# Turned score products grouped by pairs of heads in an attention and expert kernel, with other leads between its stages

**Profile.** The page is one execution under the profiler, slowest core; times in us unless marked ns, Lnnn a source line. Parts: engine busy times, 40 slices in busy tenths (PEclk is TensorE's granted clock), DMA queues, the critical chain, the costliest instruction groups (busy, mean ns, idle before and its releaser), DMA issues.

```text
span 423.3 us, 8549 instructions
## 1 busy us (share of the span) xinstructions
PE 402.4 (95%) x2492; PEld 117.7 (28%) x2492; DVE 361.5 (85%) x414; ACT 321.2 (76%) x643; POOL 76.5 (18%) x150
## 2 busy tenths in 40 slices
PE   7989899999999999999999999999999999999996
PEld 6541222222222222222222222222222122344442
DVE  6969989999999999999999999999999855566442
ACT  2473288989989989989899899899898999523332
POOL 3037300500000000000000000000004795910000
PEclk9899899999999999999999999999999999999999
DMA  6295260121002111210210021102107132053310
GB/s 165 68 270 141 89 211 0 17 56 29 23 13 62 24 29 25 46 33 13 56 27 21 11 61 22 28 23 49 33 15 284 28 103 60 12 160 115 97 52 25
DMA packets 28779, 27.49 MB, mean 65 GB/s; under 512 B 4930, under 2 KB 23876, under 8 KB 28628
## 3 DMA queue, kind: packets, MB, share of 16 engines
q1 hardware_dynamic: 28320, 27.01, 23.4%
q10 hardware_dynamic: 436, 0.20, 0.2%
HBM read 16.39 MB, written 9.45 MB: 61 GB/s over the span
## 4 chain that ended last, share of the span: by engine, by line
PE 41%; DVE 28%; issue 16%; ACT 6%; POOL 3%; DMA 2%; SPq 1%; ACTq 1%; DVEq 1%; POOLq 0%
DVE negmax L897 24%; PE ps L1124 12%; PE ps L1076 11%; ACT probs L729 6%; PE ps L1154 5%; PE ps L1147 5%; PE ps L1099 5%; POOL rec L557 1%; DVE xn L826 1%; POOL rec_step L552 1%; POOL rec_step L555 1%; DMA x_sb<-in_L_attn_x_dram 1%; PE ps L1139 1%; PE ps L1027 1%; DMA resid<-sum_rows 1%
## 5 line engine op out<-in xcount | busy, mean ns | idle before, releaser
L897 DVE TENSOR_REDUCE negmax<-ps 128x1 f32<-128x1024 f32 x256 | 300.9, 1219 | 13.2 <-PE ps L1076 10.1
L729 ACT ACTIVATE probs<-ps 128x512 f32<-128x512 f32 x512 | 263.9, 610 | 27.7 <-PE ps L1099 26.8
L1099 PE MATMUL ps<-q_buf,k_buf 50*128 50x512 bf16 x512 | 163.9, 385 | 2.7 <-ACT probs L729 0.3
L1076 PE MATMUL ps<-k_buf,q_buf 48*128 48x512 bf16 x512 | 152.4, 382 | 9.4 <-DVE negmax L897 3.2
L1124 PE MATMUL ps<-probs,v_st 128*9 128x512 f32 x1024 | 133.9, 595 | 0.7 <-ACT o_sb L718 0.7
L1076 PEld LDWEIGHTS ps<-k_buf,q_buf 48*128 48x128 bf16 x512 | 35.0, 94 | 160.2 <-DVE negmax L897 148.2
L1099 PEld LDWEIGHTS ps<-q_buf,k_buf 50*128 50x128 bf16 x512 | 39.8, 93 | 51.8 <-ACT probs L729 44.8
L607 POOL TENSOR_TENSOR mparts<-negmax,zeros 128x8 bf16<-128x8 f32 x32 | 6.5, 203 | 257.0 <-DVE negmax L897 257.0
L923 DVE TENSOR_TENSOR probs<-probs,gate_b 128x512 f32<-128x512 f32 x32 | 24.9, 782 | 24.7 <-ACT probs L711 24.7
L711 ACT ACTIVATE probs<-ps 128x512 f32<-128x512 f32 x32 | 19.1, 597 | 35.3 <-PE ps L1147 35.2
L1147 PE MATMUL ps<-h_t,w_sb 128*128 128x512 f32 x64 | 32.7, 595 | 0.2 <-ACT probs L729 0.2
(11 more groups left out here) (103 smaller groups left out, 180.2 us busy)
## 6 DMA issues: line engine op xcount, KB each, us to landing
w_sb<-in_L_ffn_w_dram SPq DMA_DIRECT2D x16, 256.0 KB, 2.8
q_buf<-q_rows SPq DMA_DIRECT2D x32, 96.0 KB, 2.1
k_buf<-k_rows SPq DMA_DIRECT2D x16, 192.0 KB, 3.2
gate_b<-gate_rows SPq DMA_DIRECT2D x1, 2048.0 KB, 7.1
q_rows<-split SPq DMA_DIRECT2D x3, 384.0 KB, 3.3
v_st<-v_all SPq DMA_DIRECT2D x8, 144.0 KB, 2.2
x_sb<-in_L_attn_x_dram SPq DMA_DIRECT2D x4, 256.0 KB, 4.4
q_buf<-mrow_sb SPq DMA_DIRECT2D x64, 2.0 KB
```

Source lines behind the costliest of these rows:

```text
L729: ac.activation(probs[:, kt % PRING, col_head(i, q, p), :], ps[:, ring_bank(i, q, "exp", p), :], ACT.Exp, scale=SCALE).then_inc(s["exp_don ...
L897: v.tensor_reduce(negmax[:, pair, par, t:t + 1], row_scores[m % 2].rearrange("p a k -> p (a k)"), AX.X, ALU.max, negate=True).then_inc(s[" ...
L1076: mm = pe.matmul(row_scores[m % 2][:, a, :], q_buf[buf][rows, pair, t * P:(t + 1) * P], k_buf[buf // 2][rows, pair, a * 512:(a + 1) * 512] ...
L1099: pe.matmul(ps[:, ring_bank(i, q, "exp", p), :], k_buf[buf // 2][rows, pair, kt * P:(kt + 1) * P], q_buf[buf][rows, pair, :], start=True, ...
```

**Starting point.**

| what | value |
|---|---|
| time, median of 3 runs | 426.54 us (425.96 to 426.68) |
| the profiled execution: its own time, its span | 425.1 us, 423.3 us |
| busy: TensorE, VectorE, ScalarE, GpSimd | 402.4 (95%), 361.5 (85%), 321.2 (76%), 76.5 us (18%) |
| row maxima, L897, 256 times | 300.9 us, 1219 ns each |
| exponentials, L729, 512 times | 263.9 us, 610 ns each |
| issue of one transfer of maxima (L372), median of 64 | 637 ns |
| issue to landing of rows of q, median | 2.1 us |
| first expert product (L1147) starts at | 360.22 us |

**Task.**

```python
# x (2, 1024, 128); 16 heads of 8 channels; 8 experts, 2 per token
mod = (silu(c) @ wmod).reshape(2, 6, 1, 128)
sa, ca, ga, sb, cb, gb = (mod[:, k] for k in range(6))   # ga, gb: sign kept, size at least 0.25
h = layernorm(x) * (1 + ca) + sa
q, k, v = heads(h @ w_q.T), heads(h @ w_k.T), heads(h @ w_v.T)
weights = softmax(einsum('bqhd,bkhd->bhqk', q, k) * 8 ** -0.5)
x = x + ga * (concat(einsum('bhqk,bkhd->bqhd', weights, v)) @ w_o.T)
h = layernorm(x) * (1 + cb) + sb
hf = h.reshape(-1, 128)          # row tok takes part for tok < 512 only
ys[tok] = sum over its 2 experts e: w[tok, e] * (gelu(hf[tok] @ w1[e]) @ w2[e])
x = x + gb * (ys + bias)
```

**Change tried.** The four turned tiles of a step now belong to two key tiles of one pair of heads instead of one key tile of four heads: the first four steps of a unit use the first pair, the last four the second, so that the second pair's maxima are waited for at the fifth step. The heads of a group are laid out accordingly. The weights of the values are 18 columns wide instead of 9, with zeros and ones so placed that a product's row group sums either head of a pair; sums and results come in two parts (odd and even key tiles), which GpSimd adds, so that a division has 13 operations instead of 11. `LEAD_COL` and `LEAD_VALUE` go from 11 and 9 to 15 and 13, `LEAD_ACC` from 2 to 6; `LEAD_MA`, `LEAD_MB` and `LEAD_ROW` stay at 17, 13 and 22. The accumulator is copied in two halves, one exponential apart. The turned gates, the turned output weights and the biased tokens move from the filling into the drain, with the copies on VectorE instead of ScalarE, and the three later divisions all stand behind the second norm on GpSimd.

```diff
-    VC = HD + 1
+    VC = 2 * HD + 2
+    HKT = KT // 2
+    DIV = 13
...
-    COL_HEADS = [1, 3, 0, 2]
-    TAIL_HEADS = [1, 0, 3, 2]
+    COL_PLACE = [(1, 0), (1, 1), (0, 0), (0, 1)]
+    TAIL_PLACE = [(1, 0), (0, 0), (1, 1), (0, 1)]
...
-        HEADS_IN = {1: (0, 1), 2 * KT: (2,), 3 * KT: (3,)}
-        DIVIDE = {4: (0, 0, 1), 5: (0, 1, 3), 6: (0, 3, 4), KT: (0, 4, 6), KT + 1: (0, 6, 8), KT + 2: (0, 8, 10),
-                  KT + 3: (0, 10, 11), TAIL + 1: (1, 0, 11), 2 * KT + 1: (2, 0, 11)}
-        TAIL_PIECES = {TAIL + 1: ("proj", 0), TAIL + 7: ("norm", 0), TAIL + 8: ("proj", 1),
-                       TAIL + 10: ("ff1", 0), TAIL + 12: ("expert", 0)}
+        HEADS_IN = {0: (0, 1), TAIL + 2: (2,), 2 * KT + 4: (3,)}
+        LATE = (None, 3, 3, 5)
+        DIVIDE = {2: (0, 0, 2), 4: (0, 2, 4), 5: (0, 4, 6), 6: (0, 6, 7), KT: (0, 7, 9), KT + 1: (0, 9, 11),
+                  KT + 2: (0, 11, 13)}
+        TAIL_PIECES = {TAIL: ("gates", 0), TAIL + 1: ("proj", 0), TAIL + 5: ("norm", 0),
+                       TAIL + 6: ("ff1", 0), TAIL + 8: ("expert", 0)}
...
+        def group_of(par, odd):
+            return 2 * (1 - par) + odd
...
         def load_k(eng, buf, g):
             for par in range(2):
-                src = k_rows.rearrange("(g r two) w n -> g two w r n", r=2, two=2)[g, par]
+                src = k_rows.rearrange("(g two r) w n -> g two w r n", r=2, two=2)[g, par]
...
         def send_output(eng, u_next, half, g):
 
-            eng.wait_ge(s["acc_copied"], u_next)
-            for j in range(QH):
-                rows = slice(j * HD, (j + 1) * HD)
-                at = j * (P // QH)
-                eng.dma_start(raw_rows[half, g][rows, :], o_sb[at:at + HD, :]).then_inc(s["o_sent"], 16)
-                sums = o_sb[at + HD:at + VC, :].rearrange("p (o n) -> p o n", o=1).to_broadcast([1, HD, CH])
-                eng.dma_start(sum_rows[half, g][rows, :].rearrange("(o d) n -> o d n", o=1), sums).then_inc(s["o_summed"], 16)
+            eng.wait_ge(s["acc_copied"], 2 * u_next)
+            for par, odd in COL_PLACE:
+                rows = slice(par * 2 * HD, (par + 1) * 2 * HD)
+                at = group_of(par, odd) * (P // QH)
+                eng.dma_start(raw_rows[odd, half, g][rows, :], o_sb[at:at + 2 * HD, :]).then_inc(s["o_sent"], 16)
+                sums = o_sb[at + 2 * HD:at + VC, :].rearrange("p (o n) -> p o n", o=1).to_broadcast([2, HD, CH])
+                eng.dma_start(sum_rows[odd, half, g][rows, :].rearrange("(o d) n -> o d n", o=2), sums).then_inc(s["o_summed"], 16)
 
         def load_heads(eng, n):
 
             b, half = n // HALVES, n % HALVES
             groups = slice(b * (G // B), (b + 1) * (G // B))
-            eng.dma_start(heads_t[:, n, :], raw_rows[half, groups].rearrange("g r n -> (g r) n")).then_inc(hd_in[n], 16)
-            eng.dma_start(resid[:, n, :], sum_rows[half, groups].rearrange("g r n -> (g r) n")).then_inc(hd_in[n], 16)
+            for odd in range(2):
+                for sums, rows in ((0, raw_rows), (1, sum_rows)):
+                    dst = odd_part[:, n, sums, :] if odd else (resid if sums else heads_t)[:, n, :]
+                    eng.dma_start(dst, rows[odd, half, groups].rearrange("g r n -> (g r) n")).then_inc(hd_in[n], 16)
...
-                if type(i) is int and i > 0 and q == KT // 2:
-                    sp.wait_ge(s["gate_spilled"], 16)
-                    sp.dma_start(gate_b[:, :, :], gate_rows.rearrange("(o e) t -> o e t", o=1).to_broadcast([P, E, FT])).then_inc(s["gate_b_in"], 16)
-                if type(i) is int and i > 0 and q == TAIL + 1:
-                    for n in range(2):
-                        sp.dma_start(w1_sb[n][:, :], w1_v[:, n, :]).then_inc(s[f"w1_in{n}"], 16)
-                        sp.dma_start(w2_sb[n][:, :, :], w2_v[:, n, :, :]).then_inc(s[f"w2_in{n}"], 16)
                 if start_of(i, q, LEAD_MA):
                     u, t, _ = stream(i, q, LEAD_MA)
                     send_max_rows(sp, u + 1, t, 0)
                 if start_of(i, q, LEAD_MB):
                     u, t, _ = stream(i, q, LEAD_MB)
                     send_max_rows(sp, u + 1, t, 1)
+                if type(i) is int and i > 0 and q == TAIL + 1:
+                    for n in range(2):
+                        sp.dma_start(w1_sb[n][:, :], w1_v[:, n, :]).then_inc(s[f"w1_in{n}"], 16)
+                    sp.wait_ge(s["gate_t_sb"], 1)
+                    sp.dma_start(gate_rows[:, :], gate_t[:, :]).then_inc(s["gate_spilled"], 16)
+                    for n in range(2):
+                        sp.dma_start(w2_sb[n][:, :, :], w2_v[:, n, :, :]).then_inc(s[f"w2_in{n}"], 16)
+                    sp.wait_ge(s["gate_spilled"], 16)
+                    sp.dma_start(gate_b[:, :, :], gate_rows.rearrange("(o e) t -> o e t", o=1).to_broadcast([P, E, FT])).then_inc(s["gate_b_in"], 16)
                 if start_of(i, q, LEAD_ACC):
                     u, t, _ = stream(i, q, LEAD_ACC)
                     send_output(sp, u + 1, t % 2, i * 2 + (q + LEAD_ACC) // KT // 2)
...
                 for k in range(a, b):
                     if n or k:
-                        pool.wait_ge(s["rec_ops"], n * 11 + k)
+                        pool.wait_ge(s["rec_ops"], n * DIV + k)
                     if k == 0:
-                        pool.wait_ge(hd_in[n], 32)
+                        pool.wait_ge(hd_in[n], 64)
+                        pool.tensor_tensor(sums, sums, odd_part[:, n, 1, :], ALU.add).then_inc(s["rec_ops"], 1)
+                    elif k == 1:
                         pool.tensor_scalar(bits, sums.bitcast(I32), -1, RECIP_BITS, ALU.mult, ALU.add).then_inc(s["rec_ops"], 1)
-                    elif k == 10:
+                    elif k == 11:
+                        pool.tensor_tensor(heads_t[:, n, :], heads_t[:, n, :], odd_part[:, n, 0, :], ALU.add).then_inc(s["rec_ops"], 1)
+                    elif k == 12:
                         pool.tensor_tensor(heads_t[:, n, :], heads_t[:, n, :], rec[:, :], ALU.mult).then_inc(s["rec_ops"], 1)
-                    elif k % 3 == 1:
+                    elif k % 3 == 2:
                         pool.tensor_tensor(rec_step[:, :], sums, rec[:, :], ALU.mult).then_inc(s["rec_ops"], 1)
-                    elif k % 3 == 2:
+                    elif k % 3 == 0:
...
+            pool.wait_ge(s["h2_made"], 1)
+            pool.wait_ge(s["gbb_tok_made"], 1)
+            pool.wait_ge(s["xn_made"], NT)
+            for n in range(CT, NT):
+                pool.tensor_tensor(x_sb[:, n, :], x_sb[:, n, :], gbb_tok[:, n // TB, :], ALU.add).then_inc(s["x_biased"], 1)
+            for n in range(1, NCH):
+                divide(n, 0, DIV)
...
-            def copy_acc(u_next):
-                ac.wait_ge(s["value_mm"], PRING + KT * u_next)
-                if type(u_next) is not int or u_next > 1:
-                    ac.wait_ge(s["o_sent"], 16 * QH * (u_next - 1))
-                    ac.wait_ge(s["o_summed"], 16 * QH * (u_next - 1))
-                ac.activation(o_sb[:, :], acc, ACT.Copy).then_inc(s["acc_copied"], 1)
+            def copy_acc(u_next, half):
+                if half == 0:
+                    ac.wait_ge(s["value_mm"], PRING + KT * u_next)
+                    if type(u_next) is not int or u_next > 1:
+                        ac.wait_ge(s["o_sent"], 16 * QH * (u_next - 1))
+                        ac.wait_ge(s["o_summed"], 16 * QH * (u_next - 1))
+                part = slice(half * CH // 2, (half + 1) * CH // 2)
+                ac.activation(o_sb[:, part], acc[:, part], ACT.Copy).then_inc(s["acc_copied"], 1)
...
-                    if p == 1 and start_of(i, q, LEAD_ACC):
-                        copy_acc(stream(i, q, LEAD_ACC)[0] + 1)
+                    if p in (1, 2) and start_of(i, q, LEAD_ACC):
+                        copy_acc(stream(i, q, LEAD_ACC)[0] + 1, p - 1)
...
+                if piece == "gates":
+                    v.wait_ge(s["gate_turned"], 1)
+                    v.tensor_copy(gate_t[:, :], ps[0:E, 3, :]).then_inc(s["gate_t_sb"], 1)
+                    v.wait_ge(s["gates_turned"], 1)
+                    v.tensor_copy(wo_t[:, :, :], ps[:, 2, B * D:2 * B * D].rearrange("p (b d) -> p b d", b=B)).then_inc(s["wo_turned_sb"], 1)
+                    v.tensor_copy(gbb_tok[:, :, :], ps[:, 2, 0:B * D].rearrange("p (b d) -> p b d", b=B)).then_inc(s["gbb_tok_made"], 1)
...
             def col_tile(i, q, p):
 
                 u, buf, kt = stream(i, q, LEAD_COL)
-                pair, par = col_head(i, q, p) // 2, col_head(i, q, p) % 2
+                par, odd = col_place(i, q, p)
+                pair, tile = kt // HKT, 2 * (kt % HKT) + odd
                 rows = slice(HG * par, HG * par + ROWS + MROWS)
                 if kt == 0 and p == 0:
                     pe.wait_ge(s["m_rows_a"], 32 * (u + 1))
-                if kt == 0 and p == 1:
+                if kt == HKT and p == 0:
                     pe.wait_ge(s["m_rows_b"], 32 * (u + 1))
                 ring_free(pe, i, q, "exp", p)
```

(173 more changed lines are left out.)

5 lines of the change are left out of this document (2 added, 3 removed).

**Predicted.** VectorE, 85% busy, was taken to set the pace while scores are reduced. 426.5 + 40 (waits for maxima) - 4 (drain) + 2 (experts) = 464 us, range 442 to 480.

**Effect.** New time over old: 1.2003, so slower.

The changed kernel took 511.08 us (median of 4 runs, 509.34 to 514.11) against 426.61 us before, a ratio of 1.2003 (95% interval 1.1955 to 1.2052). The forecast was 464 us, at most 480: the direction came, at more than twice the size (+84.5 us instead of +37.5).

What follows compares the result with a forecast made beforehand.

Steps and rivals of the forecast that it cites:

- That the output would delay the second pair's maxima, and TensorE with them: SyncE's queue: output issued ahead of the second-pair maxima delays them, so ScalarE waits some 3.3 us a unit.
- That VectorE would lose about 2.7 us a unit, 40 us in all: Row maxima: VectorE has part of a tile left, loses about 2.7 us in fifteen of sixteen units, +40 us.
- That the drain would gain 4 us, the second norm setting the first expert product: Drain: six steps remain instead of ten; second normalisation sets first expert product near 356.6 instead of 360.2, -4 us.
- That the experts would lose 0 to 5 us to GpSimd's divisions: Experts: three late divisions, 13 operations each, all behind the second normalisation, may hold them 0 to 5 us, counted +2.

**Why the direction was right and the size wrong.**

The main cause of the slowdown is the order of work on SyncE's queue. The change moved the output of a finished unit, eight transfers whose issue holds the queue for 5.2 us, one step ahead of the row maxima of the unit's second pair of heads, which TensorE needs two steps after turning them. In 15 of 16 units TensorE waited for them, 49.8 us in all, and VectorE, whose maxima set the pace, ran dry. With the output issued behind the maxima and all else of the change kept, the kernel took 438.2 us instead of 511.1; with half of it behind, 452.7.

- **That the output would delay the second pair's maxima, and TensorE with them: right.** The forecast had ScalarE wait 3.3 us a unit; it waited 3.40. The Trainium skill, Perfetto Trace Analysis, section "What 'DMA-bound' means", counts an issuing engine whose track is solid with transfers as a limit of its own, that window being the making of descriptors and not the moving of data. The trace agrees for 5.2 of a unit's 24.2 us: transfer follows transfer at 0.35 or 0.7 us each.
- **That VectorE would lose about 2.7 us a unit, 40 us in all: the step that failed, by its size.** It lost about 4.7; the maxima took 75.2 us longer, and 70.6 of these were gone with the output issued behind them. The forecast counted the wait once, and took 0.6 us off ScalarE's 3.3 for the part of a tile that VectorE has left. VectorE waited 3.09 us in it, and then a second time for 1.84 us, for two reasons. The wait uses up the finished tile that otherwise covers TensorE's other products, so that what it saves is paid afterwards: with the clock held this cost 0.47 us, and with half of the output behind the maxima VectorE's idle time grew by 13.0 us for 12.5 us of TensorE's waits. And after the wait TensorE got a granted clock of 0.56 for 3.9 us: with 14 extra products of 128 rows put into each wait it kept 1.00, and the kernel took 492.7 us, 18.4 less, although these products held up the first unit, which has no output ahead, by 3.2 us. With 14 of 48 rows it kept 1.00 behind 7 of 14 waits, with a second wait of 0.47 or 0.48 us, and fell behind the other 7, with 1.18 to 1.98 us. The Trainium skill, TensorE: Matmul & The Clock Gate, section "HAM oscillation — how this bites in real kernels", tells of a kernel whose clock falls anew at each wait for a transfer; the trace agrees: the clock was 0.50 to 0.62 over the 3.8 us behind each of the 14 waits before the drain, and 0.925 over the span where the run with the output behind has 0.98. The forecast did not ask what the clock does in such a wait.
- **That the drain would gain 4 us, the second norm setting the first expert product: right in size by luck, wrong in its reason.** It went from 23.25 to 18.9 us. The forecast carried the norm's length over from before; from the first residual addition to the last normalised row it now took 5.4 us (421.58 to 426.99) instead of 10.9; GpSimd, which divided beside it before, was idle beside it now, and no run tested that this is why. The last exponentials, ending at 433.13 us, released the first expert product at 433.18, late by the same wait for maxima, so that a gain and a delay that were not forecast came close to the number; with the output behind the maxima the drain takes 16.0 us.
- **That the experts would lose 0 to 5 us to GpSimd's divisions: too low, and for another reason.** They lost 11.4, and none of the three projections among them waited for its division. By the timelines some 6.2 us of it are the wait for the second pair of expert weights: the next four steps, which otherwise follow each other at 0.86 us, had ended by 456.97 instead of 450.8 us. The load was issued at 446.93, behind the last unit's output and heads, 13.7 us after the first expert product where it had been 10.8; after that wait too the clock was 0.58, for 3.8 us. About 0.9 us are a third projection among them, 0.8 the later start of the second layer behind the broadcast gates, and some 3 us waits for VectorE's gate products right after the three projections. These took on average 1279 ns where they took 782 before. The Trainium skill, SBUF — State Buffer, section "Who interferes with whom", says that a VectorE instruction with two inputs in SBUF contends with a GpSimd one that reads there; the traces agree: GpSimd is busy nearly throughout here, and in the kernel before the same product took 0.98 to 1.32 us while GpSimd divided and 0.68 or 0.69 after its last division. These shares were read from the timelines and not tested one by one.
- **Not foreseen: 2.1 us ahead of the first maximum.** 1.6 of them are there when VectorE normalises the first rows (from 10.23 us instead of 8.61); GpSimd's new fill of the value weights with zeros, 3.51 to 7.44 us, lies beside the norm before it. No run tested whether that is the cause.

**What to carry to other kernels.**

When a lead shrinks, follow the small transfer it depends on through the queue that issues it, and see what stands in front: here 5.2 us of issue that had been free became the longest wait of 15 of 16 units, and one line's order undid 73 of 84 us. Price a new wait in front of the pacing engine twice: its length, and what has to be refilled after it, by the granted clock of the stretch that follows.

**What was not expected of the hardware.**

TensorE's granted clock after the wait could fall although TensorE worked through most of the wait. Nearly idle in it, TensorE got 0.50 to 0.62 afterwards, behind each of 14 waits. With 14 products of 48 rows in the wait it got 0.50 to 0.65 behind 7 of them and 1.00 behind the other 7, after being busy 3.23 of 3.70 us in one of the former and 3.15 of 3.70 in one of the latter; with as many of 128 rows (3.22 of 3.40 us in one wait) it got 1.00 behind all 14. What parted the two halves, and whether the number of rows matters, no run shows. The small transfers of maxima, 2 KB each, hold SyncE's queue for 0.64 us apiece, longer than the 0.35 us of an output of 32 KB.
